# Two small loads issued earlier, warm-up products 14 + 3 for 10 + 8, and a new order on all engines

### Which function is being tuned?

```python
x = x + attn_a(layernorm(x), w_qkv, b_qkv, w_dense, b_dense)
x = x + ffn(layernorm(x), W_base, b_base, A_w, B_w, router_w, cores)
x = x + attn_b(layernorm(x), Wq, Wk, Wv, Wo)
x = x + ffn(layernorm(x), W_base, b_base, A_w, B_w, router_w, cores)

def attn(...):                       # a: rope base 1e6, scale 1/16; b: base 1e4, scale 1/4
    q, k = rope(q), rope(k)
    probs = softmax(where(causal, q @ k.T * scale, min))
    return (probs @ v) @ w_out.T
def ffn(x, ...):
    probs = softmax(x @ router_w.T)
    mixed = einsum(einsum(x @ A_w.T, cores), probs)
    return x @ W_base.T + b_base + mixed @ B_w.T * 2
```

### What was edited?

The loads of `cores` and `bw` are issued behind the first weight chunk; before, they stood behind the masks. The warm-up before the first transposes has 14 products for 10, the one between the first and the second transpose 3 for 8. Each engine's string is another order of the same steps. In TensorE's string the product `w` keeps its place; in ScalarE's its copy moves back, and the rounding of the second weight chunk (`I`) stands ahead of the first normalisation (`b`). The beginnings are shown.

```diff
-WARM_START, WARM_SECOND, WARM_MAXIMA = 10, 8, 2
+WARM_START, WARM_SECOND, WARM_MAXIMA = 14, 3, 2
...
     "tensor": spelled("tensor",
-        "ccddddgwhhhghhihhhgicjjjdhjhjjhcdghjjhhkihdgjjhkhhjjjhijhjgmmjjhhkknnjjjhohomkihjhjhjhjhjjhjdjjjhhkgjjmkihhjjh"
+        "ccddddgwhhhghhihhhgicjjjdhjhjjhcdghjjhhkihdgjhkjhhjjjihjhjmmgjhjjnhkkhnjjmjhohoikhjhjhjhjjhjdjjjhhkgjjkihmjjhj"
...
     "vector": spelled("vector",
-        "ababIIccIIddeafedfdehhhebhhfhhhabcdhhehfcdhhhlfehfdhhhhhlmmehhlnnhhomhhhhhhfdhhlepmhhhhhfhhnnloqhphhhqrhhmlshh"
+        "ababIIcIIdcdeafedfdehhhahfhbbhhhecdhhfhcdehhhelfhdfhlhhhhmmehnhlhnmhhohhhhfhdhhlphmhhhhhnnehqfholhhhplrhqshmmh"
...
     "scalar": spelled("scalar",
-        "IbIbccIIffgfgifwbgcijjIbjjcjgfIijfjjgjjjjijjgjjjnnjjIjifjjjjjjjjjjgjiIjjjfjjjjjnjnjjjjgqijIjjjrqjjjjIjjjjjjnsj"
+        "IIbbcIIcffgfgibbgcijjjfIwjjjcgfjjifgjjjjijjjgjnIjjInjjjifjjjjjjjIjgjjijjjIjjjjjnnIfjjqjjjgijjjjjrIjjjjjjqjjjj"
...
     "gpsimd": spelled("gpsimd",
-        "aadddadaeedddIIIeedppIqqIIIIpAAqDdpqADdADdDdIIpqpq"),
+        "aadddaeeaddddIIIdIIppqqIIeepqAAIDdpDAqdADdDdIIpqpq"),
     "sync": spelled("sync",
-        "HiiHiiHHiiHiHHHHHiJJiiiiJJJJ"),
+        "iHHiiiHiHHHiHiHiJJJHHiiJiiJJ"),
...
             chunk(0)
+            sp.dma_start(cores_sb, cores_t).then_inc(lora_loaded, 16)
+            sp.dma_start(bw_sb, bw_t).then_inc(lora_loaded, 16)
             chunk(1)
...
             sp.dma_start(seen_sb[:, BANK - QB:BANK], tail).then_inc(masks_loaded, 16)
-            sp.dma_start(cores_sb, cores_t).then_inc(lora_loaded, 16)
-            sp.dma_start(bw_sb, bw_t).then_inc(lora_loaded, 16)
             tile(2)
```

More of the change, by code:

```diff
@@ L233 @@
     "tensor": spelled("tensor",
-        "ccddddgwhhhghhihhhgicjjjdhjhjjhcdghjjhhkihdgjjhkhhjjjhijhjgmmjjhhkknnjjjhohomkihjhjhjhjhjjhjdjjjhhkgjjmkihhjjh"
-        "jjhjhkkhjjjhnjnjoojhjjgkkihjjhjhrkjhjjhmjjjsjjhhjjmkknjjjhjjnoojrukkisvJurjjjvjjJjjjmkkjjjsjjCjjjCnkkDmdnoouvJ"
-        "DrGdsCgvuGJDhghhChdhiDhGdhgjGhjjhhjjhijjjhhkhjhjjjhjgkihjjhjhkkjhjjmjhjjhjjhjjhjkkimjjjnnjjkkjjjojjjojjjkkjjjr"
+        "ccddddgwhhhghhihhhgicjjjdhjhjjhcdghjjhhkihdgjhkjhhjjjihjhjmmgjhjjnhkkhnjjmjhohoikhjhjhjhjjhjdjjjhhkgjjkihmjjhj"
+        "jhhkkhjjjhnnjjjhohojjjgkikhjhjhjjjrkjhjsjhjjmhjjjmkkhhjjjrjjnjnkkismuoojjvjjvujrJjjJjjjnkkjsjjCjjjCkkDmdnuoovJ"
+        "DrGdsCgvuGJDhghhChdhDihGdghGhjjhjjhjhjjhikhjghhjhjjjhjkihjjjhhkkjjjhhjjmjjhjjhjjkkijjmjnjjkknjjjojjjojjjkkjjjr"
         "jjjjkkmmnnoosvurJsvuJ"),
     "vector": spelled("vector",
-        "ababIIccIIddeafedfdehhhebhhfhhhabcdhhehfcdhhhlfehfdhhhhhlmmehhlnnhhomhhhhhhfdhhlepmhhhhhfhhnnloqhphhhqrhhmlshh"
-        "mnthnorpqstJrlAJBABsmCCltnmnDEopdeqFJABrDEfstFCdefJAhBhhDEChFdhehDEfFhdehhhhfhhhhhlhhhlhmhhhhmlnnopqrlmmnnopsq"
+        "ababIIcIIdcdeafedfdehhhahfhbbhhhecdhhfhcdehhhelfhdfhlhhhhmmehnhlhnmhhohhhhfhdhhlphmhhhhhnnehqfholhhhplrhqshmmh"
+        "hhrnntlmsopqtJAJBABrstnCClDmEFnopqJdeADfEBrstCFdefJADhBhhEChdFheDhfEFdhehhhhhfhhhhhhlhhlhhmhhmlnnopqrlmmnnopsq"
         "trJstJ"),
     "scalar": spelled("scalar",
-        "IbIbccIIffgfgifwbgcijjIbjjcjgfIijfjjgjjjjijjgjjjnnjjIjifjjjjjjjjjjgjiIjjjfjjjjjnjnjjjjgqijIjjjrqjjjjIjjjjjjnsj"
-        "jIjjnIjjuriqsjujrjjjjjjBBjjjsjjjCjjnCDdnuFqfrDGBdFsCgufGDgBCFdiDfGFdgGjjjjjifjjjjjjjgjijjjjjjjjjjjIIjjjijjnjjj"
-        "jjnjjjjjjjqjjjjjrjjnnsqursu"),
+        "IIbbcIIcffgfgibbgcijjjfIwjjjcgfjjifgjjjjijjjgjnIjjInjjjifjjjjjjjIjgjjijjjIjjjjjnnIfjjqjjjgijjjjjjrIjjjjjjqjjjj"
+        "jsjjjrnniIsujjjqujjjjjrjBnjBjjjjsjjCCDnFduqDfrGBFdsCgufGDgBCFdDifGFdgGjjjjifjjjjgjjjjjijjjjjjjjjjjIIjjjijjnjjj"
+        "jjnjjjjjjjqjjjjrjjjnnsqursu"),
     "gpsimd": spelled("gpsimd",
-        "aadddadaeedddIIIeedppIqqIIIIpAAqDdpqADdADdDdIIpqpq"),
+        "aadddaeeaddddIIIdIIppqqIIeepqAAIDdpDAqdADdDdIIpqpq"),
     "sync": spelled("sync",
-        "HiiHiiHHiiHiHHHHHiJJiiiiJJJJ"),
+        "iHHiiiHiHHHiHiHiJJJHHiiJiiJJ"),
 }
```

### Where does the old version spend its time?

One profiled execution on the slowest core, in us unless ns is written; L12 is line 12 of the kernel. 1 busy time (PEld: TensorE's weight loads), 2 busy tenths in 40 slices (PEclk: granted clock), 3 DMA queues, 4 the chain that ended last, 5 costly groups with the idle time before them and its releaser, 6 DMA issues.

```text
span 225.9 us, 4025 instructions; the slowest of 8 cores (223.4 to 225.9 us)
## 1 busy us (share of the span) xinstructions
PE 212.6 (94%) x1374; PEld 153.8 (68%) x1374; DVE 159.5 (71%) x482; ACT 140.8 (62%) x299; POOL 71.2 (32%) x88
## 2 busy tenths in 40 slices
PE   6499989999999999999999999999999999798993
PEld 5379767876667556567669659998875665454881
DVE  1298976999979899599544645777889996234551
ACT  2462687678747586796936791397396869475140
POOL 3914618209062200266341612253220007111020
PEclk9799999999999999999999999999999999999998
DMA  5897003000500020023161000000000000100011
GB/s 128 245 225 230 3 3 96 3 1 1 192 6 3 0 74 0 0 73 99 44 176 37 25 0 3 0 0 4 1 1 6 0 1 0 51 0 1 3 44 49
DMA packets 7252, 10.32 MB, mean 46 GB/s; under 512 B 2144, under 2 KB 3760, under 8 KB 7232
## 3 DMA queue, kind: packets, MB, share of 16 engines
q1 hardware_dynamic: 7232, 10.06, 15.5%
HBM read 8.91 MB, written 0.52 MB: 42 GB/s over the span
## 4 chain that ended last, share of the span: by engine, by line
PE 77%; DVE 7%; DMA 6%; ACT 4%; SPq 2%; issue 2%; POOL 0%; DVEq 0%; ACTq 0%
PE scores L896 12%; PE ctx_ps L915 11%; PE work L795 10%; PE work L865 9%; PE work L812 9%; PE work L818 8%; PE work L814 8%; PE scores L901 4%; DMA probs<-in_w 4%; DVE work L1110 3%; DMA QT<-minus_max 2%; PE work L997 1%; ACT QT L609 1%; PE work L998 1%; SPq L444 1%
## 5 line engine op out<-in xcount | busy, mean ns | idle before, releaser
L687 ACT ACTIVATE probs<-scores 128x512 f32<-128x512 f32 (+1 forms) x128 | 66.2, 571 | 24.1 <-PE scores L896 12.7
L896 PE MATMUL scores<-QT,KT 128*128 128x512 f32 (+1 forms) x128 | 46.2, 428 | 1.2 <-DMA QT<-minus_max 1.2
L865 PE MATMUL work<-KT,QT 128*128 128x384 f32 (+11 forms) x144 | 42.2, 380 | 0.9 <-ACT KT L666 0.6
L1110 DVE CUSTOM_DVE_ANT_0 work<-work,seen_sb 128x288 f32<-128x288 f32 (+7 forms) x64 | 34.7, 609 | 2.9 <-PE work L865 2.7
L865 PEld LDWEIGHTS work<-KT,QT 128*128 128x128 f32 x144 | 25.5, 190 | 8.4 <-DVE rowmax L1110 2.0
L915 PE MATMUL ctx_ps<-probs,V 128*32 128x512 f32 (+1 forms) x256 | 29.9, 573 | 0.0
L525 POOL TENSOR_TENSOR rstd<-veps,neghalf 128x1 f32<-128x1 f32 x14 | 7.8, 558 | 65.7 <-DVE veps L1035 65.7
L896 PEld LDWEIGHTS scores<-QT,KT 128*128 128x128 f32 x128 | 23.5, 190 | 7.0 <-DMA QT<-minus_max 2.1
L544 POOL TENSOR_TENSOR rot<-qk,sin_sb 128x160 f32<-128x160 f32 (+1 forms) x24 | 13.8, 593 | 32.4 <-DVE qk L1056 23.3
L1114 DVE TENSOR_REDUCE rowmax<-work 128x2 f32<-128x128 f32 (+7 forms) x48 | 20.0, 464 | 2.8 <-PE work L874 2.6
L812 PE MATMUL work<-w_hi,xT_hi 128*128 128x384 f32 (+1 forms) x64 | 20.3, 334 | 0.7 <-DVE w_lo L1197 0.3
(11 more groups left out here) (124 smaller groups left out, 436.7 us busy)
## 6 DMA issues: line engine op xcount, KB each, us to landing
stage<-in_w SPq DMA_DIRECT2D x6, 384.0 KB, 3.5
stage<-in_wd SPq DMA_DIRECT2D x4, 512.0 KB, 4.3
stage<-in_wf SPq DMA_DIRECT2D x2, 536.0 KB, 5.6
x_sb<-in_x SPq DMA_DIRECT2D x4, 256.0 KB, 5.8
probs<-in_w SPq DMA_DIRECT2D x2, 384.0 KB, 9.0
x_own<-x_sb SPq DMA_DIRECT2D x4, 128.0 KB, 2.7
out_x<-x_own SPq DMA_DIRECT2D x2, 256.0 KB, 2.1
b_sb<-in_b SPq DMA_DIRECT2D x1, 384.0 KB, 8.5
```

Source lines behind the costliest of these rows:

```text
L687: nc.scalar.activation(probs[:, s % RING, lo:hi], scores[:, s % SCORE_BANKS, lo:hi], ACT.Exp).then_inc(exp_done, 1)
L865: ins = nc.tensor.matmul(bank(unit)[:, 0:len(gs) * keys], QT[:, n % QRING, q, j * P:(j + 1) * P], KT[:, layer, gs[0]:gs[-1] + 1, 0:keys], ...
L896: ins = nc.tensor.matmul(scores[:, s % SCORE_BANKS, lo:hi], KT[:, layer, g, i * P:(i + 1) * P], QT[:, n % QRING, g // 2, lo:hi], start=Tru ...
L1110: drained(nc.vector.tensor_tensor_reduce(bank(unit)[:, 0:keys], bank(unit)[:, 0:keys], seen[:, BANK - keys:BANK], 1.0, MASKED, ALU.add, AL ...
```

### What were the times without the change?

| what | us |
|---|---|
| median of 3 runs | 230.41 (228.83 to 251.5) |
| the profiled execution | 227.69 |
| its span on the slowest core | 225.9 |
| TensorE products busy (PE) | 212.6 |
| VectorE, ScalarE, GpSimd busy | 159.5, 140.8, 71.2 |
| PE waits for the first normalised tile | 3.2 |

### What was expected?

The prediction took loads to bound the kernel at first and TensorE from about 36 to 180 us. Its terms summed to about nothing, perhaps half a microsecond down, and it predicted 229.4 us, range 225.5 to 232.0.

### Faster or slower?

Change in run time: +0.7%.

The changed kernel is slower by a little: its median is 230.0 us (20 runs) beside 228.87 us for the kernel before (20 runs), a ratio of 1.007 with the interval 1.0044 to 1.0097. By the ratio that is some 1.6 us. The ratio leaves out the four slow runs of each kernel (over 244 us); of the sixteen left of the changed kernel, twelve have a mean span over the cores of 226.2 to 226.8 us and four of 227.9 to 228.4 us, among them the profiled execution.

The account below looks back on a forecast made before the run.

Parts of the forecast that it names:

- the LoRA copy: In the chain of waits at 30.86 us: its 0.48 us moves behind score exponentials, giving up to 0.5 us back.
- the long middle: From about 36 to 180 us, TensorE the limit: same products in another order, put at 1 us either way.
- only hidden stalls: In the middle: all that reordering TensorE's same products can give, put at 1 us either way.
- the two loads ahead of the second chunk: At the start: they delay the other loads' issue by about 0.9 us, costing 0.2 to 0.9 us on the path.
- ScalarE's two roundings: Before the first normalisation: rounding two chunks delays the first transpose by perhaps 1 us, still before the last chunk.
- only waits longer: Warm-ups at the start: they lie ahead of the chunk's arrival, so one ending sooner gains nothing.
- the tail: At the end, where TensorE works 15.96 of 21 us: it keeps its sequence.
- the strongest way to the other side: In the middle: new interleaving frees 6 us of unseen waits, ending at 224 us; faster by over 2% given 0.16.

### Why was the prediction wrong?

The forecast was no change, a little downward (229.4 us for what was taken as 230.4); the kernel became slower by 0.7% (0.44 to 0.97%), 230.0 beside 228.87 us. The direction didn't hold. That 229.4 stands so near 230.0 is luck: the kernel before was taken 1.5 us too slow, from three runs, and the change went the other way by about as much. Nor do the forecast's own terms give it: loads of 0.2 to 0.9 us less 0.5 us for the LoRA copy are 0.3 us down to 0.4 us up, with 1 us either way from the middle, and not the 1.0 us down that lies between 230.4 and 229.4.

The main cause is the new order of the engines. With the new orders alone, on the old start, the kernel took 231.36 us, 1.26% longer (0.82 to 1.70%); with the new loads and warm-ups alone, on the old orders, 227.98 us, 0.28% shorter (0.03 to 0.52%).

The step that failed is the one on the long middle, from the first exponential to VectorE's last copy of an attention context. It said that TensorE, busy for 39.97 of 40 us, does the same products in another order, and so can give "only hidden stalls", put at 1 us either way around zero; that a reordered queue could make TensorE wait openly for a transfer had no term. In the profiled execution, one of the longer ones, the middle grew by 2.5 us (174.46 for 171.95), and in two ways:

- 1.43 us are stalls that a busy engine hides. After the change TensorE counts as busy for 39.95 of the 40 us from 60 to 100, as good as before, though its products start further apart. The mean rest of the middle, without its gaps, is 171.2 to 172.1 us in each of the eight kernels profiled with the new order of the middle, and 170.3 and 170.4 in the two with the old one. Two kernels with the new start in whose profiles TensorE waits for no copy of row maxima (the small transfer that the scores of a half need), one with each order, took 229.13 and 227.98 us, 0.5% apart by the medians and 0.72% by their ratios to the kernel before (1.0044 and 0.9972), and their rests differ by 1.05 us; that leaves this cause as most of the loss. Line by line these two differ at the scores for the maxima (1.37 us more, where TensorE needs a working bank that VectorE must first empty) and at the scores for the exponentials (0.42 us more), and other lines give 0.7 us back. At points where both have done the same steps, about half of this delay of the changed kernel has arisen by 64 us, most of it from 50 us on, where VectorE has little room (21.59 of 24 us busy from 36 to 60, 21.69 before), and the other half arises after 126 us. That an order of VectorE can do this was seen in one place, in one execution: in the old kernel one copy of 0.68 us put ahead of eight row maxima set TensorE back by about 0.4 us, without a gap on TensorE; in the measured time that change was not told from nothing (0.22% longer, 0.05% shorter to 0.49% longer).
- 1.04 us in the profile are waits for row-max copies (1.85 for 0.81 us). The first of them, at 35 us, now stood behind the second 512 KB load in the same queue and took 3.38 us instead of 1.88, at a wait of 0.54 us; put ahead of that load it took 1.90 again, and in that profile no copy was waited for. That kernel was still 0.44% slower than the one before, so the copies are the smaller part. The other 0.50 us are copies near the end that landed late (1.31 for 0.81 us); that they do so in most runs is not shown.

What stays open is which placement in the new order makes the 1.0 to 1.8 us by which the rests differ. TensorE's old order from about 50 to 58 us didn't bring it back, nor did the old place of the context copy on VectorE, nor the old order of three engines from 174 us on; with the old order kept until 58 us the loss came just behind it (230.72 us, 1.11% longer). No run put the old order back between 126 and 174 us. That no single step is the cause, but how the engines' orders fit together, is argued from these, not shown.

The other steps:

- That the two loads ahead of the second chunk cost 0.2 to 0.9 us on the path: no cost shows. The last split of the weights ends at 16.59 us, for 16.69 before (means of the cores); with the new orders and the old loads it ends at 16.07, but the cores of one execution lie more than 1 us apart. With the loads and the warm-ups changed alone the kernel got no slower (0.28% shorter).
- That ScalarE's two roundings, put first, delay the first transpose by about 1 us, still before the last chunk: so it was, 10.28 for 9.16 us on the slowest cores, though 1.7 us in the mean of the cores (10.50 for 8.77). But it was wrong to say of the warm-ups that one that ends sooner "only waits longer": with the new orders and eight products instead of three behind the later transposes, the second transposes came at 14.6 us, for 12.6 with three, and the first exponential at 35.27, for 34.43. The shorter warm-up repairs what the new order delays.
- That the LoRA copy, 0.48 us of the chain, moves off and gives up to 0.5 us back: the copy left the chain, and nothing came of it; the first exponential is 0.36 us later.
- That the tail keeps its sequence: the tail takes as long as before, 19.10 for 19.12 us.
- That the middle frees 6 us and the kernel ends at 224 us, the strongest way to the other side: the mechanism, unseen waits for banks and exponentials, fits what was found, with the sign reversed and a quarter of the size (1.43 us).

The Trainium skill says in "Perfetto Trace Analysis", section "Identifying the Most-Contended Engine", that the share of time in which matmuls count as busy is a poor measure of how near the limit TensorE is. This case agrees: 39.97 and 39.95 of 40 us, with a middle that differs by 1.4 us outside its gaps.

### What carries over to other kernels?

A TensorE that is busy for 99.9% of a stretch isn't thereby at its limit: a new order of the engines can move the time by 0.7% with no new gap, so compare when both kernels have done the same set of steps, not their busy shares. Ask of each reordered queue what a small transfer on the path now stands behind. Look where the profiled execution lies among the others before its sizes are taken for the kernel's: here it was one of the four longest of sixteen. And try the halves of a change one at a time: here one half gave 0.3% and the other cost 1.3%.

### What did the runs show of the hardware?

A copy of row maxima is issued as two small transfers of 4 KB. In these runs the last of it mostly landed about 1.8 us after the second issue, or, at a few places of a program, after 3 us and more, with no large load ahead of it in its queue; in most of these a single part of it came late while a 16 KB packet of the instruction queue ran. The before kernel had one such place (3.13 us, median of the cores), the changed one two (3.47 and 3.36), and in the profile with forty instructions more on TensorE's stream both were in time and another was late (2.93). The Trainium skill, "Runtime: NRT & Kernel Launch", section "Instruction fetch mechanics", says that an engine's instructions come in 16 KiB blocks by a DMA queue of its own and that the cost is mostly hidden. The blocks agree with the profile (11 packets, 0.18 MB); the cost was hidden from TensorE's issue as far as the records show, but a copy that TensorE waits for may pay it. That the two meet on one DMA engine is argued: in five other kernels, and on two of the eight cores of the before kernel, packet and last copy ran together and the copy was in time.
